# Wide weight tiles in another stage, rounded weights without GpSimd, and a new order of the softmax steps in one attention

## The edit

The order of the 26 weight tiles changes: 11 narrow ones in self0 (7 before the last head is copied out, 4 behind it), the 4 wide ones at the end of cross0, 11 narrow ones in self1 (7 and 4). None is rounded between the residuals. A tile is rounded as ffn1's rows already were: two scaled copies on ScalarE and three passes on VectorE, without the subtraction on GpSimd; in the self attentions the second copy lies in the memory of the probabilities `p`. In self1 GpSimd gathers all eleven tiles at once. In cross1 the transposes of the weights stand behind the last weight loads, and the scales are stored behind the load of the mask. In ffn1 the multiplication with the up scales moves from GpSimd to a pass of its own on VectorE, and the up products stand one tile further ahead. In self1 (`prompt`) the reciprocal stands behind the remainder of the tile before, and the high half directly behind the exponential. The two transposes of a tile have a semaphore each.

```diff
+        self.prompt = causal and not rope
...
-            if L.name == "self0":
-                m["wy"], m["wm"], m["wr"] = sb("wy0", [P, 4 * D], F32, s), sb("wm0", [P, 2 * D], F32, s), sb("wr0", [P, 4 * D], BF16, s)
-            if L.name == "self1":
-                m["wy"], m["wm"], m["wr"] = sb("wy3", [P, 2 * FI], F32, s), sb("wm3", [P, 2 * FI], F32, s), sb("wr3", [P, 2 * FI], BF16, s)
+            if L.causal:
+                m["wy"], m["wr"] = sb(f"wy{li}", [P, (6 if L.rope else 11) * D], F32, s), sb(f"wr{li}", [P, 4 * D], BF16, s)
...
-        ITEMS = [("gu", i) for i in range(15)] + [("d", t) for t in range(D // P)] + [("gu", i) for i in range(15, GU)]
-        EARLY = {"self0": range(0, 8), "self1": range(15, 19)}
-        LATER = {"self0": range(8, 15), "self1": range(19, 26)}
-        IN_LN = 3
+        ITEMS = [("gu", i) for i in range(IT)] + [("d", t) for t in range(D // P)] + [("gu", i) for i in range(IT, GU)]
+        EARLY = {"self0": range(0, 7), "self1": range(15, 22)}
+        LATER = {"self0": range(7, 11), "cross0": range(11, 15), "self1": range(22, 26)}
...
+        def local(k):
+
+            return k if k < 11 else k - 11 if k < 15 else k - 15
 
         def item_buffers(k):
 
-            m, w = mem[names.index("self0" if k < 15 else "self1")], FI if ITEMS[k][0] == "d" else D
-            y, r = (t[:, slot(k) * w:slot(k) * w + w] for t in (m["wy"], m["wr"]))
-            s = slot(k) % 2 if k < 15 else slot(k)
-            return y, m["wm"][:, s * w:s * w + w], r
-
-        def items_done(k, ring):
-
-            return k - ring + 1 if k < 15 else (k - 1 if k >= 17 else 0) if k < 19 else max(19, k - 3)
+            j = local(k)
+            if ITEMS[k][0] == "d":
+                hi, lo = (t[:, :, :, :].rearrange("p e c n -> p (e c n)") for t in mem[names.index("ffn0")]["gu"])
+                return hi.bitcast(F32)[:, j % 2 * FI:j % 2 * FI + FI], lo.bitcast(F32)[:, 0:FI], hi[:, 4 * FI:5 * FI]
+            m, s = mem[names.index("self0" if k < 11 else "self1")], j % (6 if k < 11 else 11)
+            return m["wy"][:, s * D:s * D + D], m["p"][:, j % 2, :], m["wr"][:, j % 4 * D:j % 4 * D + D]
+
+        def kept_slot(k):
+
+            return 0 if ITEMS[k][0] == "d" else local(k) % 4
+
+        def kept_count(k):
+
+            return 16 * sum(kept_slot(j) == kept_slot(k) for j in range(k))
...
-                if items_done(k, 2) > 0:
-                    sp.wait_ge(q_ok, items_done(k, 2))
+                if t >= 2:
+                    sp.wait_ge(q_ok, k - 1)
                 sp.dma_start(item_buffers(k)[0], a["wdown"][t * P:(t + 1) * P, :]).then_inc(wd_in[t % 2], 16)
...
-                for k in LATER.get(names[li - 1], ())[-IN_LN:] if li else ():
-                    keep(k)
-                if L.masked:
-                    sp.wait_ge(q_a, len(ITEMS))
-                    sp.dma_start(kept["s"].rearrange("(c p) -> p c", p=P), q_scale[:, 0:X_COL], allow_slow_non_contiguous=True).then_inc(s_kept, 16)
                 if L.rms:
                     sp.wait_ge(ln_x, NT * li)
                     sp.dma_start(mem[li]["g"][:, :], a["gqk"]).then_inc(const_in, 16)
                 if L.masked:
                     sp.wait_ge(ln_x, NT * li)
                     sp.dma_start(mem[li]["m8"][:, :, :], a["mask"].partition_broadcast(P)).then_inc(const_in, 16)
+                    sp.wait_ge(q_a, len(ITEMS))
+                    sp.dma_start(kept["s"].rearrange("(c p) -> p c", p=P), q_scale[:, 0:X_COL], allow_slow_non_contiguous=True).then_inc(s_kept, 16)
...
-                    if L.causal and qt == QT - 1 and n:
+                    if L.causal and qt == QT - 1 and (n or it is not None and L.prompt):
                         sp.wait_ge(o_mm, at(lambda n: c["u"] + n, n, it))
                         sp.nop(nofuse=True)
                     sp.wait_ge(p_norm, at(count, n, it))
                     sp.nop(nofuse=True)
-                    sp.dma_start_transpose(m["pT"][0][:, qt, 0:w // P, :], m["ph"][:, qt % 2, 0:w]).then_inc(tr_in[qt], 16)
+                    sp.dma_start_transpose(m["pT"][0][:, qt, 0:w // P, :], m["ph"][:, qt % 2, 0:w]).then_inc(tr_hi[qt], 16)
                     sp.wait_ge(p_lo, at(count, n, it))
                     sp.nop(nofuse=True)
-                    sp.dma_start_transpose(m["pT"][1][:, qt, 0:w // P, :], m["pl"][:, qt % 2, 0:w]).then_inc(tr_in[qt], 16)
+                    sp.dma_start_transpose(m["pT"][1][:, qt, 0:w // P, :], m["pl"][:, qt % 2, 0:w]).then_inc(tr_lo[qt], 16)
...
                 units(sp, unit, L)
-                if L.name == "self1":
-                    load_down(15)
-                    load_down(16)
                 transposed(UNITS - 1, None, QT - 1)
                 wo(8)
                 wo(9)
                 for k in EARLY.get(L.name, ()):
                     keep(k)
-                    if L.name == "self1" and k + 2 < 19:
-                        load_down(k + 2)
+                if L.rms:
+                    sp.wait_ge(o_mm, c["u"] + UNITS)
+                    sp.wait_ge(p_lo, c["s"] + QT * UNITS)
+                    load_down(11)
+                    load_down(12)
+                for h in range(10, H):
+                    wo(h)
+                    if L.rms and h in (11, 12):
+                        keep(h)
+                        load_down(h + 2)
+                for k in LATER.get(L.name, ())[2 if L.rms else 0:]:
+                    keep(k)
                 if L.masked:
                     sp.wait_ge(job_mm, c["job"] + L.before(UNITS + 1))
                     for i in range(4):
-                        sp.wait_ge(q_kept[i], 16 * sum(slot(k) == i for k in range(len(ITEMS))))
+                        sp.wait_ge(q_kept[i], 16 * sum(kept_slot(k) == i for k in range(len(ITEMS))))
+                    for ch in range(2 * XC + IT):
+                        sp.dma_start_transpose(*turned(ch)).then_inc(wt_in, 16)
                     sp.wait_ge(s_kept, 16)
-                for h in range(10, H):
-                    wo(h)
-                    if L.masked:
-                        for ch in range(4 * (h - 10), min(4 * (h - 10) + 4, 2 * XC + IT)):
-                            sp.dma_start_transpose(*turned(ch)).then_inc(wt_in, 16)
-                if L.masked:
                     sp.wait_ge(o_mm, c["u"] + UNITS)
                     sp.wait_ge(p_lo, c["s"] + QT * UNITS)
                     sp.dma_start(mem[names.index("ffn1")]["sB"][:, :], kept["s"].partition_broadcast(P)).then_inc(s_in, 16)
-                for k in LATER.get(L.name, ())[:-IN_LN]:
-                    keep(k)
...
                 i = ITEMS[k][1]
-                if items_done(k, 4) > 0:
-                    pool.wait_ge(q_ok, items_done(k, 4))
+                if k in range(6, 11):
+                    pool.wait_ge(q_ok, k - 5)
                 nc.gpsimd.indirect_dma_start(out=item_buffers(k)[0], out_offset=None, in_=a["wgate" if i < IT else "wup"],
-                                             in_offset=bass.IndirectOffsetOnAxis(ap=idx[:, i % IT:i % IT + 1].bitcast(mybir.dt.uint32), axis=0)).then_inc(row_in[slot(k)], 16)
-
-            def round_rows(k):
-
-                y, M, q = item_buffers(k)
-                pool.wait_ge(q_m, k + 1)
-                if k == 19:
-                    pool.wait_ge(q_kept[1], 16 * earlier(18, "gu") + 32)
-                if earlier(k, "gu") + earlier(k, "d") and k not in (15, 16):
-                    pool.wait_ge(q_kept[slot(k)], 16 * (earlier(k, "gu") + earlier(k, "d")))
-                nc.gpsimd.tensor_tensor(q, y, M, ALU.subtract).then_inc(q_ok, 1)
-                if ITEMS[k][0] == "gu" and k + 4 in range(0, 15 if k < 15 else 26):
-                    gather(k + 4)
+                                             in_offset=bass.IndirectOffsetOnAxis(ap=idx[:, i % IT:i % IT + 1].bitcast(mybir.dt.uint32), axis=0)).then_inc(row_in[local(k)], 16)
...
-                    def times_up(t):
-                        pool.wait_ge(fs_ok, t + 1)
-                        nc.gpsimd.tensor_tensor(m["SG"][:, t % 2, :], m["SG"][:, t % 2, :], m["sB"][:, FI:2 * FI], ALU.mult).then_inc(gs_ok, 1)
-
-                    pool.wait_ge(s_in, 16)
-                    times_up(0)
-                    for t in range(NT):
-                        if t + 1 < NT:
-                            times_up(t + 1)
-                        if t:
-                            inv_std(t - 1)
+                    for t in range(NT - 1):
+                        inv_std(t)
                     inv_std(NT - 1)
                     continue
...
-                if L.name == "self0":
+                if L.causal:
                     pool.wait_ge(idx_in, 16)
-                    for k in range(4):
-                        gather(k)
-                for k in EARLY.get(L.name, ()):
-                    round_rows(k)
-                if L.name == "self1":
-                    for k in range(19, 23):
+                    for k in range(0, 11) if L.rope else range(15, 26):
```

(115 more changed lines are left out.)

## The program it belongs to

```python
x = _layernorm(x + _L0_attn_ref(x, ...))          # causal self attention, with rotary positions
x = _layernorm(x + _L0_xattn_ref(x, ctx, ...))    # cross attention over 1024 context rows, q and k normalised
x = _layernorm(x + _L0_ffn_ref(x, ...))           # 4 experts, silu(gate) * up
x = _layernorm(x + _L1_attn_ref(x, ...))          # causal self attention
x = _layernorm(x + _L1_xattn_ref(x, ctx, mask, ...))  # cross attention, 8 key heads for 16 query heads
x = _layernorm(x + _L1_ffn_ref(x, ...))           # fp8 feed forward, below

def _qlinear(qx, scale_x, scale, W, idx, out_idx=None):
    Wr = W[:, idx]
    w_scale = jnp.max(jnp.abs(Wr), axis=1, keepdims=True) / FP8_MAX
    qw = _fp8(Wr / w_scale)
    y = qx * scale_x @ (qw * w_scale).T * scale
    ...
qx, sx, sc = _reorder_quantize_x(xf, up_reorder_index)
g = _qlinear(qx, sx, sc, w_gate, up_reorder_index, out_idx=down_reorder_index)
u = _qlinear(qx, sx, sc, w_up, up_reorder_index, out_idx=down_reorder_index)
t = jax.nn.silu(g) * u
qt, st, sct = _reorder_quantize_x(t, down_reorder_index)
y = _qlinear(qt, st, sct, w_down, down_reorder_index)
```

## Baseline

| | |
|---|---|
| time, median of 3 runs | 2785.51 us (2782.92 to 2787.16) |
| the profiled execution's own time, and its span | 2783.92 us, 2782.1 us |
| mean granted clock of TensorE | 0.952 |
| TensorE matmul busy | 2465.7 us, 89% |
| VectorE busy | 1854.6 us, 67% |
| ScalarE busy | 1567.3 us, 56% |
| GpSimd busy | 778.9 us, 28% |

### Profiler output for the unedited kernel

One profiled execution on the slowest core, in us unless ns is written; L12 is line 12 of the kernel. 1 busy time (PEld: TensorE's weight loads), 2 busy tenths in 40 slices (PEclk: granted clock), 3 DMA queues, 4 the chain that ended last, 5 costly groups with the idle time before them and its releaser, 6 DMA issues. The chain is left out here.

```text
span 2782.1 us, 58623 instructions
## 1 busy us (share of the span) xinstructions
PE 2465.7 (89%) x21584; PEld 1580.1 (57%) x21584; DVE 1854.6 (67%) x3337; ACT 1567.3 (56%) x2692; POOL 778.9 (28%) x705
## 2 busy tenths in 40 slices
PE   6888888879999999999789999995699999997864
PEld 4555555446666666665456666652366666663322
DVE  4667776557777777772565666655488888881687
ACT  4666665148877887882244555530177777771232
POOL 4565666811110011122241222226100011022132
PEclk9999999989999999999899999997799999998886
DMA  3333335425666666665213434343287777786000
GB/s 89 84 70 82 82 71 112 118 44 107 115 117 115 109 109 114 115 126 125 101 59 65 101 79 101 80 111 94 12 149 152 146 145 147 145 164 136 10 0 31
DMA packets 777602, 273.62 MB, mean 98 GB/s; under 512 B 746096, under 2 KB 748912, under 8 KB 775792
## 3 DMA queue, kind: packets, MB, share of 16 engines
q1 hardware_dynamic: 775696, 265.85, 46.1%
q0 software_dynamic: 1760, 5.77, 0.8%
HBM read 84.55 MB, written 6.44 MB: 33 GB/s over the span
## 5 line engine op out<-in xcount | busy, mean ns | idle before, releaser
L860 ACT ACTIVATE ph<-p,ri 128x1024 bf16<-128x1024 f32 (+4 forms) x512 | 437.4, 854 | 473.5 <-DVE ri L1162 396.2
L1172 DVE SCALAR_TENSOR_TENSOR pl<-p,ri,ph 128x1024 bf16<-128x1024 f32 (+4 forms) x512 | 511.7, 1000 | 138.4 <-issue 74.2
L1232 PE MATMUL ps<-wo_hi,v_hi 128*128 128x128 bf16 x2688 | 479.1, 220 | 60.3 <-DMA wo_lo<-pl 59.5
L1234 PE MATMUL ps<-wo_hi,v_lo 128*128 128x128 bf16 x2688 | 478.8, 220 | 0.0
L1233 PE MATMUL ps<-wo_lo,v_hi 128*128 128x128 bf16 x2688 | 478.8, 220 | 0.0
L871 ACT ACTIVATE p<-p,nb 128x1024 f32<-128x1024 f32 (+4 forms) x512 | 435.5, 851 | 46.8 <-DVE nb L1155 36.7
L1232 PEld LDWEIGHTS ps<-wo_hi,v_hi 128*128 128x128 bf16 x2688 | 263.6, 98 | 130.2 <-DMA wo_lo<-pl 80.1
L1232 PE MATMUL ps<-k_hi,q_hi 128*128 128x512 bf16 (+3 forms) x768 | 271.9, 354 | 37.3 <-DVE k_lo L1125 31.0
L1233 PEld LDWEIGHTS ps<-wo_lo,v_hi 128*128 128x128 bf16 x2688 | 263.8, 98 | 38.9
L1234 PE MATMUL ps<-k_hi,q_lo 128*128 128x512 bf16 (+3 forms) x768 | 271.6, 354 | 0.0
L1233 PE MATMUL ps<-k_lo,q_hi 128*128 128x512 bf16 (+3 forms) x768 | 271.5, 354 | 0.0
(11 more groups left out here) (187 smaller groups left out, 5875.9 us busy)
## 6 DMA issues: line engine op xcount, KB each, us to landing
raw_kv<-in_wkvself SPq DMA_DIRECT2D x32, 512.0 KB
raw_q<-in_wqself SPq DMA_DIRECT2D x32, 256.0 KB
wo_hi<-ph SPq DMA_TRANSPOSE x512, 3.2
wo_lo<-pl SPq DMA_TRANSPOSE x512, 3.1
raw_q<-in_woself SPq DMA_DIRECT2D x32, 256.0 KB
raw_q<-in_wqcross SPq DMA_DIRECT2D x32, 256.0 KB
raw_q<-in_wocross SPq DMA_DIRECT2D x32, 256.0 KB
raw_kv<-in_wkvcross SPq DMA_DIRECT2D x24, 256.0 KB
```

What stands on the lines that cost most here:

```text
L860: nc.scalar.activation(m["ph"][:, qt % 2, 0:w], m["p"][:, qt % 2, 0:w], ACT.Copy, scale=ri[:, qt % 2:qt % 2 + 1]).then_inc(p_norm, 1)
L1172: nc.vector.scalar_tensor_tensor(out=m["pl"][:, qt % 2, 0:w], in0=m["p"][:, qt % 2, 0:w], scalar=ri[:, qt % 2:qt % 2 + 1], in1=m["ph"][:, ...
L1232: nc.tensor.matmul(o, l(0), r(0), start=first, stop=False)
L1234: return nc.tensor.matmul(o, l(1), r(0), start=False, stop=last)
```

## On the chip

Change in run time: -3.0%.

The changed kernel takes 2700.96 us (median of 4 runs, 2700.0 to 2704.58) against 2784.72 us of the kernel before: 83.8 us less. The ratio is 0.9701, with a 95% interval of 0.9684 to 0.9718. The span of the profiled execution falls from 2782.1 to 2699.9 us, and 2711 us had been forecast.

The account below looks back on a forecast made before the run. Inside the attention units TensorE was taken as the limit, so its waits counted. Gains of 29, 18, 6, 16, 17 and 3 less a price of 15 made 74 us, so 2711 us, between 2692 and 2740.

Parts of the forecast that it names:

- The end of the second self attention: Second self attention's end: removing wide tiles brings the head copy some 20 us earlier and saves 15.8 and about 13: 29 us.
- The end of the second cross attention: Second cross attention's last weights: loading all ahead of the 19 transposes removes 18 us of TensorE's waits for split weights.
- The layer norms: Both self attentions: no tile rounded between residuals, so 30.2 us of waits for normalised rows fall by about 16, eight each.
- The last stage: ffn1: final rounding without GpSimd beside it, less 0.5 us unhidden of a new vector pass: 2.4 us in seven tiles, 17.
- The price in the first cross attention: First cross attention's end: wide tiles cost about 7 us each, two stand ahead of the last weight loads: 15 us lost.
- The end of the first self attention: First self attention: gives the remaining 6 us of the 38.3 us of TensorE's waits for last split weights.
- The new order of the softmax steps: Second self attention: a shorter way to the transpose, where about 15 us of transpose waits lie, gains 3 us.
- The strongest way to the other side: ScalarE waits for a late reciprocal; 0.8 us reaching TensorE in 128 tiles loses 102 us: 2813 us; chance of slower 0.03.

## Afterwards

### Why the prediction was right, and where it was not

Forecast were 74 us of gain, 2711 us; measured were 84, 2701 us. The direction and most of the terms were right. One price and one gain were mis-sized (15 us forecast and 22.8 measured, 6 and 1.6), one gain of 3 us did not come, and one of 15 us was not seen. That the sum came so near is in part luck: the unseen gain covered what the others missed.

**The main cause** of the result is that TensorE no longer waits at the seams between stages for work that stood behind other work in a queue, and that in the last stage no GpSimd pass lies beside VectorE's last rounding pass. Four parts were put back, each alone, in the changed kernel: the four 1408 wide weight tiles at the end of the second self attention made it 19 us slower, the transposes of the rounded weights between the last weight loads 20 us, the multiplication with the up scales on GpSimd 20 us, the store of the scales ahead of the load of the mask 15 us. These are not four parts of one sum: the first of the runs also moved four narrow tiles into the first self attention, and about 10 of its 19 us lie there. By the stages of the two traces, the change gained 32.7 us at the end of the second self attention, 22.1 at the end of the second cross attention, 18.3 in the last stage, 15.1 at the start of the second cross attention, 20.1 in the two layer norms of the self attentions and 1.6 at the end of the first, and lost 22.8 at the end of the first cross attention and 4.9 elsewhere.

**The end of the second self attention**, forecast 29 us as the sum of two of TensorE's waits: 32.7 us. Right, and for the reason given. The wide tiles were a load, a wait, a rounding and a store in series, 13.3 us from one store to the next, while narrow ones now come every 2.96 us; the last head is copied out 23 us earlier, where 20 were forecast. With the wide tiles back in the same place but rounded without GpSimd, they still came only every 11 us and the stretch was 32 us longer, so it was their place far more than GpSimd that counted. That run also gathered the narrow tiles late again, which was not separated.

**The end of the second cross attention**, forecast 18 us because all last weights are loaded ahead of the 19 transposes: 22.1 us. Right: with the transposes back between the loads TensorE waits 17.9 us for the last split weights, a wait that the changed kernel does not have.

**The layer norms** of the self attentions, forecast 16 us because no tile is rounded between two residuals any more: 20.1 us. This part was not undone alone. It is read from the traces: eight tiles take 43 to 44 us where nothing is rounded between them, as in the first cross attention before and after, and 53 to 54 us where three are. The residual behind the first rounded tile came 9.4 us after the one before it, and now comes 5.6 us after it. GpSimd's order in these layer norms was changed too, and its share was not measured.

**The last stage**, forecast 17 us, because the last rounding pass takes 4.45 us beside GpSimd and 1.6 alone: 18.3 us. A tile takes 13.80 us in place of 16.54. The new pass on VectorE was forecast to cost 0.5 us a tile; from the maximum to the last rounding pass it costs 0.1. The Trainium skill (SBUF — State Buffer, section "SBUF: two separate sides") says that a VectorE operation with two SBUF inputs and a GpSimd operation that reads SBUF take one pair of ports in turn, each for the whole instruction, and the later one stands still. The traces agree: with the multiplication back on GpSimd the VectorE pass of 1.62 us lasted 4.46 and ended 1.5 us behind GpSimd's. The up products stood one tile later again in that run, as before, and this was not tried alone.

**The price in the first cross attention**, forecast 15 us from "about 7 us in series" for a wide tile: 22.8 us. This is the term that was mis-sized. Its own three parts (1.63, 2.84 and 4.2 us) add up to 8.7 and not to 7, and even so it left out the load and the store. The trace shows 12 us from tile to tile: store and load of the next 5.4, its maximum and scales 2.1, and only then the three rounding passes of the tile before, 4.5. This was there to read before: the same order made 13.3 us a tile in the second self attention, 7.9 of it idle. The forecast also had the weight loads alone as the price. They are not: with the loads moved ahead, TensorE's wait for split weights shrank from 20.8 to 2.4 us and the first layer norm statistics still came 74.9 us behind the last score tile (74.6 in the changed kernel), because VectorE itself was at the wide tiles; the kernel took 2694.7 us.

**The end of the first self attention**, forecast 6 us as the whole of a wait there: 1.6 us. The wait was for split weights, and it went from 6.5 to 4.7 us only. GpSimd's first split there starts 7 us earlier than before (492.6 against 499.5 us), although its last gathers still wait for rounded tiles, with six buffers for eleven. But the third split then waits 4.5 us for its weights: their loads stand in SyncE's queue behind the stores of seven rounded tiles and start at 498.9 us, only 2.6 us earlier than before. The forecast took the whole wait as gone and left this queue out.

**The start of the second cross attention**, not forecast: 15.1 us, the largest miss. The exchange of two DMAs was in the diff, and a wait of 14.1 us of TensorE for its first keys was in the trace; I did not follow it to the mask. With the store of the scales put back ahead of the mask the kernel took 2716.3 us, and the mask landed 19.5 us after its issue in place of 3.9. The Trainium skill (DMA: Bandwidth & Descriptors, section "Queues, rings and completion order") says that each DMA engine consumes the descriptors of one ring in order. By that rule a load waits for a slow store whose descriptors went into the same rings first, and the trace agrees: in the kernel before the mask took 17.5 us behind a store of 15.6.

**The new order of the softmax steps** in the second self attention, forecast 3 us of gain from a shorter way to the transpose: none. TensorE's waits for transposes there went from 20.6 (about 15 had been assumed) only to 19.2 us, and are 19.5 with the old order put back. The units of that stage took 3.2 us more; with the old order put back ScalarE waits for the reciprocal in place of the maximum, and the way from the stage's start to its first layer norm statistics takes 443.3 us against 443.0. The strongest way to the other side, 0.8 us lost in each of 128 tiles, did not come about either: ScalarE waited 25 us for reciprocals in 270 us, but TensorE's waits for transposes stayed at 60 us over the run.

### What to carry to other kernels

Where one engine is busy nearly all the time inside the stages (here 193 of 200 us), look at the seams: list its few long waits there and ask of each what stood ahead in the queue of the engine that ends it. Then ask the same of the queue that would end it next: here a gain of 6 us shrank to 1.6 because loads stood behind stores. A double buffered loop brings nothing when the first step of the next item, which waits for its load, stands in an in-order queue ahead of the last steps of this item. Moving such a loop away from one seam is paid for at another; price it by the period that the trace shows, not by the sum of its instructions.

### What the hardware showed that was not expected

A strided store of 13 KB, one four byte number at a time, took 14 to 17 us to land, and a 256 KB load issued behind it on the same queue 17.5 to 19.5 us, against 3.9 us ahead of it.

With the multiplication on GpSimd, a GpSimd pass over 1408 columns took 4.16 us where the first of the stage took 3.16: it had started 1.16 us before a VectorE pass with two SBUF inputs ended. The next such VectorE pass took 4.46 us in place of 1.62 and ended 1.5 us behind GpSimd's.

TensorE ran the same 21584 products in 2454.2 us of busy time in place of 2465.7, at a mean granted clock of 0.965 in place of 0.952. The layer norm of the second self attention shows where this comes from: the same 198 products took 41.1 us of busy time at a mean granted clock of 0.89 before, when TensorE stood still longer between them, and 39.7 us at 1.00 after.
